# A graph network's last layers: the ball attention's projection and statistics computed inside the spline stage, its result passed on through DRAM

**Profiler page.** How to read it: one execution, slowest core, us unless ns; L and a number is a source line. 1 busy time by engine, 2 the same in 40 slices (tenths; PEclk the granted TensorE clock), 3 DMA queues, 4 the chain that set the end, 5 groups by cost and what they waited for, 6 DMA issues and landing times. The chain is left out here.

```text
span 3861.4 us, 60077 instructions
## 1 busy us (share of the span) xinstructions
PE 3054.3 (79%) x12447; PEld 2311.9 (60%) x12448; DVE 2123.0 (55%) x3972; ACT 1155.2 (30%) x2555; POOL 1133.6 (29%) x1249
## 2 busy tenths in 40 slices
PE   3755656554798869999997999999968877647978
PEld 1633333332455747777776888888857655534567
DVE  6355555556788254444522565566658865883231
ACT  1000000000787323333332000000029965643312
POOL 3155555552121010000001555555530003740023
PEclk9866676666899889999998999999989988978979
DMA  1577777774776010000001665666640000004144
GB/s 57 191 222 224 226 236 226 225 234 121 214 220 198 20 67 1 1 7 8 7 7 61 180 188 176 188 181 190 190 124 0 1 20 1 1 0 178 74 142 137
DMA packets 224544, 457.56 MB, mean 118 GB/s; under 512 B 30140, under 2 KB 113541, under 8 KB 223037
## 3 DMA queue, kind: packets, MB, share of 16 engines
q1 hardware_dynamic: 163390, 263.24, 21.4%
q0 software_dynamic: 61056, 193.06, 17.5%
HBM read 366.85 MB, written 90.33 MB: 118 GB/s over the span
## 5 line engine op out<-in xcount | busy, mean ns | idle before, releaser
L517 PE MATMUL bank<-scores_k,scores_hotT 128*128 x864 | 393.2, 602 | 300.3 <-DVE scores_hotT L547 178.7
L1650 PE MATMUL bank<-conv_w,conv_eT 128*128 128x256 f32 x2520 | 582.6, 381 | 0.0
L1650 PEld LDWEIGHTS bank<-conv_w,conv_eT 128*128 128x128 f32 x2520 | 482.2, 191 | 66.6
L1591 POOL DMA_INDIRECT conv_h<-table_h,conv_ix x424 | 410.6, 968 | 337.6 <-ACT conv_ix L1580 185.9
L517 PEld LDWEIGHTS bank<-scores_k,scores_hotT 128*128 128x128 f32 x864 | 228.5, 292 | 446.4 <-issue 413.8
L495 POOL DMA_INDIRECT x<-table_qv,scores_ix x324 | 306.4, 946 | 412.1 <-ACT scores_ix L485 311.7
L1387 ACT ACTIVATE area<-bank,nodes_bi,nodes_sc 128x320 f32<-128x320 f32 x320 | 197.5, 617 | 373.3 <-PE bank L1304 373.3
L485 ACT ACTIVATE scores_ix<-src 128x2 int32 x216 | 44.0, 203 | 773.9 <-DVE scores_qk L554 518.7
L1534 DVE SCALAR_TENSOR_TENSOR x<-bank,nodes_w,x 128x256 f32<-128x256 f32 x200 | 96.7, 484 | 319.7 <-PE bank L1313 319.7
L906 PE MATMUL bank<-attend_pv,attend_hot 128*128 128x260 f32 x864 | 238.7, 404 | 35.6 <-DVE attend_pv L887 16.2
L1580 ACT ACTIVATE conv_ix<-src 128x2 int32 x212 | 43.2, 204 | 717.5 <-issue 530.4
(11 more groups left out here) (438 smaller groups left out, 5392.8 us busy)
## 6 DMA issues: line engine op xcount, KB each, us to landing
conv_eT<-in_edges SPq DMA_DIRECT2D x212, 384.0 KB
attend_v<-edge_v SPq DMA_DIRECT2D x216, 256.0 KB, 3.0
edge_v<-x SPq DMA_DIRECT2D x162, 256.0 KB
edge_v<-scores_qv SPq DMA_DIRECT2D x54, 256.0 KB
hidden_rows<-rows SPq DMA_DIRECT2D x25, 512.0 KB, 4.3
top_wd<-in_top_wd SPq DMA_DIRECT2D x8, 1024.0 KB, 11.9
conv_h<-table_h,conv_ix POOLq DMA_INDIRECT x424
x<-in_x SPq DMA_DIRECT2D x2, 3200.0 KB, 13.0
```

What stands on the lines that cost most here:

```text
L517: mm = nc.tensor.matmul(banks[u % UN][:, g * F:(g + 1) * F], hotT[:, u % UN, g * P:(g + 1) * P], k[:, bass.ds(t, 1), :].rearrange("p t f - ...
L1591: nc.gpsimd.indirect_dma_start(out=h[:, u, g, :], out_offset=None, in_=m.d_h, in_offset=bass.IndirectOffsetOnAxis(ap=ix[:, u * G + g:u * G ...
L1650: mm = nc.tensor.matmul(banks[u][:, g * F:(g + 1) * F], eT[:, u, g, c], w[:, c], start=c == 0, stop=c == EC - 1)
```

**Old kernel.**

| | us |
|---|---|
| median of 3 runs | 3859.15 |
| lowest, highest | 3853.52, 3874.43 |
| profiled execution, its own time | 3863.13 |
| its span in the profile | 3861.4 |

**Reference program.**

```python
# x (3125 nodes, 256 features), 50000 edges, edge_attr (50000, 384)
x = x + gnn0(layernorm(x)) + mix0(x)
x = x + ffn0(layernorm(x))
xn = layernorm(x)
# L1 gnn: edge convolution, then splines of its sums
agg = segment_sum((edge_attr @ W_edge.T + b_edge) * (xn @ W_node.T + b_node)[src], dst)
sp = b_splines(agg)                            # 7 cubic bases per feature
g = silu(agg) @ base_weight.T + einsum('nik,oik->no', sp, spline_weight * scaler)
# L1 mix: attention on the Poincare ball, from the same xn
h = logmap0(proj(xn))                          # artanh(|xn|) / |xn| per row
h = relu(batchnorm(h @ w_qkv))                 # 768 channels, statistics over the nodes
t = logmap0(proj(proj(expmap0(h))))
cat = concat(t, pointwise(depthwise(t)))       # 1536 channels
q, k, v = split(logmap0(proj(proj(expmap0(cat)))))
out = einsum(einsum(v, relu(k)), relu(q)) / sum(v)
m = expmap0(conv(logmap0(expmap0(out))) + b_res)
x = x + g + m
x = x + top_expert(layernorm(x))
```

**Patch.** In the spline stage every tile now also scales and turns a tile of `m.rows` three tiles ahead, and projects two or three of the 60 pieces; ScalarE copies them into a staging buffer, VectorE takes their statistics, and SyncE writes them to DRAM in ten pieces of 320 nodes. The row norms are worked out from the variances that the last layer norm had found. The loops of ScalarE and VectorE are unrolled; ScalarE reads the turned sums from PSUM; TensorE's spline products of a tile stand two tiles behind. The ball stage reads the projection back in five chunks of 640 nodes. The weights of the spline stage and of the projection are loaded at the start of the edge convolution. The removed lines of `ball_attention` are those of the kernel above from the squares to the statistics. What else is left out in the diff: tile and semaphore declarations, and the chain of small operations on `[128, 25]` that turns norms into factors, which moves from one stage to the other.

```diff
@@ node_layers, VectorE @@
                                 moments(2, m.x[:, tiles(q)])
+                                c_(nc.vector.tensor_copy(m.last_var[:, tiles(q)], mv[:, 2, :, 1]))
@@ edge_convolution, SyncE @@
                 sp.dma_start(w[:], a["gnn1_wedge"]).then_inc(loaded, 16)
                 sp.dma_start(b[:], a["gnn1_bedge"]).then_inc(loaded, 16)
+                for to, x in ((m.base_w, "base_w"), (m.spline_w, "spline_w"), (m.scaler, "spline_scaler"), (m.ball_w, "ball_w")):
+                    sp.dma_start(to, a[x]).then_inc(later, 16)
...
+                sp.wait_ge(later, 64)
@@ spline_layer @@
-    assert NT % SETS == 1
+    UNITS = MT * NC
+    AHEAD = 3
-        wb = st.sb("wb", [P, FT, F])
-        ws = st.sb("ws", [P, FT, KS, F])
-        scaler = st.sb("scaler", [P, FT, F])
+        wb, ws, scaler, w = m.base_w, m.spline_w, m.scaler, m.ball_w
+        tT = m.area[:, 0:FT * NP].rearrange("p (f n) -> p f n", f=FT)
         knot = st.sb("knot", [P, KS + 2])
-        sT = st.sb("sT", [P, SETS, FT * P])
         base = st.sb("base", [P, SETS, FT, P])
-        near = st.sb("near", [P, SETS, KS, FT * P])
-        wide = st.sb("wide", [P, SETS, KS, FT * P])
+        near = st.sb("near", [P, 2, KS, FT * P])
+        wide = st.sb("wide", [P, 2, KS, FT * P])
         spl = st.sb("spl", [P, SETS, KS, FT * P])
+        hst = st.sb("hst", [P, 2, MT, CW])
+        stats = st.sb("stats", [P, MT, NC, 6])
...
+        def units(t):
+            return range(-(-UNITS * t // NT), -(-UNITS * (t + 1) // NT))
             def _(sp):
-                for to, x in ((wb, "base_w"), (ws, "spline_w"), (scaler, "spline_scaler")):
-                    sp.dma_start(to[:], a[x]).then_inc(loaded, 16)
-                sp.wait_ge(loaded, 48)
+                for n in range(NC):
+                    sp.wait_ge(h_kept, MT * (n + 1))
+                    sp.dma_start(m.d_t[:, :, n * CW:(n + 1) * CW], hst[:, n % 2]).then_inc(stored[n % 2], 16)
+                for u in range(2):
+                    sp.wait_ge(stored[u], 16 * (NC // 2))
...
+                def turn(t):
+                    if t >= 2:
+                        pe.wait_ge(copied, t - 1)
+                        pe.wait_ge(own_act, KS * (t - 1))
                     for f in range(FT):
+                        tr = nc.tensor.transpose(banks[t % 2][:, f * P:(f + 1) * P], m.sums[:, t, f * P:(f + 1) * P], m.ident[:])
                     tr.then_inc(turned, 1)
 
+                def products(t):
                     pe.wait_ge(bases, t + 1)
+                    if t >= 2:
+                        pe.wait_ge(added, t - 1)
+                    out = banks[2 + t % 2][:, 0:F]
                     for f in range(FT):
+                        nc.tensor.matmul(out, base[:, t % SETS, f], wb[:, f], start=f == 0, stop=False)
                     for f in range(FT):
                         for k in range(KS):
+                            mm = nc.tensor.matmul(out, spl[:, t % SETS, k, f * P:(f + 1) * P], ws[:, f, k],
                                                   start=False, stop=f == FT - 1 and k == KS - 1)
                     mm.then_inc(made, 1)
+                def turn_rows(t):
+                    pe.wait_ge(scaled, t + 1)
+                    if t:
+                        pe.wait_ge(tcopied, t)
+                    for f in range(FT):
+                        tr = nc.tensor.transpose(banks[4][:, f * P:(f + 1) * P], m.rows[:, t, f * P:(f + 1) * P], m.ident[:])
+                    tr.then_inc(tmade, 1)
+                def project(j):
+                    n, k = divmod(j, MT)
+                    pe.wait_ge(tcopied, -(-(n + 1) * CW // P))
+                    if j >= 3:
+                        pe.wait_ge(h_kept, j - 2)
+                    for f in range(FT):
+                        mm = nc.tensor.matmul(banks[5 + j % 3][:, 0:CW], w[:, f, k * P:(k + 1) * P], tT[:, f, n * CW:(n + 1) * CW],
+                                              start=f == 0, stop=f == FT - 1)
+                    mm.then_inc(h_made, 1)
+                turn(0)
+                for t in range(AHEAD):
+                    turn_rows(t)
+                for t in range(NT + 2):
+                    if t + 1 < NT:
+                        turn(t + 1)
+                    if t + AHEAD < NT:
+                        turn_rows(t + AHEAD)
+                    if t < NT:
+                        for j in units(t):
+                            project(j)
+                    if t >= 2:
+                        products(t - 2)
...
             @block.scalar
             def _(act):
+                act.wait_ge(norms, 1)
+                nc.scalar.activation(norm[:], norm[:], ACT.Sqrt).then_inc(norms, 1)
+                act.wait_ge(lns, 1)
+                nc.scalar.activation(f1[:], f1[:], ACT.Ln).then_inc(ln, 1)
+                def keep_rows(t):
+                    act.wait_ge(tmade, t + 1)
+                    nc.scalar.activation(tT[:, :, t * P:(t + 1) * P], banks[4][:, 0:F].rearrange("p (f n) -> p f n", f=FT),
+                                         ACT.Copy).then_inc(tcopied, 1)
+                def front(t):
+                    u = t % SETS
+                    act.wait_ge(turned, t + 1)
+                    if t >= SETS:
+                        act.wait_ge(made, t - SETS + 1)
+                    if t >= 2:
+                        act.wait_ge(bases, t - 1)
+                    sT = banks[t % 2][:, 0:FT * P]
+                    nc.scalar.activation(base[:, u].rearrange("p f n -> p (f n)"), sT, ACT.Silu).then_inc(copied, 1)
+                    for k in range(KS):
+                        nc.scalar.activation(near[:, t % 2, k], sT, ACT.Abs, scale=2.0, bias=knot[:, k:k + 1]).then_inc(own_act, 1)
+                def back(t):
+                    u = t % SETS
+                    act.wait_ge(own_act, t * KS + KS)
+                    if t >= 2:
+                        act.wait_ge(bases, t - 1)
+                    nc.scalar.activation(wide[:, t % 2], near[:, t % 2], ACT.Relu, scale=-1.0, bias=knot[:, KS:KS + 1]).then_inc(wides, 1)
+                    act.wait_ge(wides, t + 1)
+                    nc.scalar.activation(spl[:, u], wide[:, t % 2], ACT.Square).then_inc(squares, 1)
+                    nc.scalar.activation(near[:, t % 2], near[:, t % 2], ACT.Relu, scale=-1.0, bias=knot[:, KS + 1:KS + 2]).then_inc(nears, 1)
+                def keep_units(t):
+                    for j in units(t):
+                        n, k = divmod(j, MT)
+                        act.wait_ge(h_made, j + 1)
+                        if n >= 2:
+                            act.wait_ge(stored[n % 2], 16 * (n // 2))
+                            act.wait_ge(h_seen, j - 2 * MT + 1)
+                        nc.scalar.activation(hst[:, n % 2, k], banks[5 + j % 3][:, 0:CW], ACT.Copy).then_inc(h_kept, 1)
                 act.wait_ge(knots, 1)
+                front(0)
+                for t in range(AHEAD):
+                    keep_rows(t)
+                back(0)
+                for t in range(NT):
+                    if t + AHEAD < NT:
+                        keep_rows(t + AHEAD)
+                    if t + 1 < NT:
+                        front(t + 1)
+                    keep_units(t)
+                    if t + 1 < NT:
+                        back(t + 1)
...
             @block.vector
+                c(nc.vector.reciprocal(f2[:], m.last_var[:]))
+                c(nc.vector.scalar_tensor_tensor(norm[:], m.last_var[:], -LN_EPS, f2[:], ALU.add, ALU.mult))
+                nc.vector.tensor_scalar(norm[:], norm[:], float(F), 0.0, ALU.mult, ALU.max).then_inc(norms, 1)
...
+                def scale(t):
+                    nc.vector.tensor_scalar(m.rows[:, t], m.rows[:, t], f1[:, t:t + 1], None, ALU.mult).then_inc(scaled, 1)
+                for t in range(AHEAD + 1):
+                    scale(t)
+                c(nc.vector.tensor_scalar(scaler, scaler, 1.0 / 6.0, None, ALU.mult))
...
+                def compute(t):
+                    u, v = t % SETS, t % 2
+                    dve.wait_ge(squares, t + 1)
+                    c(nc.vector.tensor_tensor(spl[:, u], spl[:, u], wide[:, v], ALU.mult))
+                    dve.wait_ge(nears, t + 1)
+                    c(nc.vector.tensor_tensor(wide[:, v], near[:, t % 2], near[:, t % 2], ALU.mult))
+                    c(nc.vector.scalar_tensor_tensor(wide[:, v], wide[:, v], -4.0, near[:, t % 2], ALU.mult, ALU.mult))
+                    nc.vector.tensor_tensor(spl[:, u], spl[:, u], wide[:, v], ALU.add).then_inc(bases, 1)
+                def add(t):
+                    dve.wait_ge(made, t + 1)
+                    nc.vector.tensor_tensor(m.x[:, t], m.x[:, t], banks[2 + t % 2][:, 0:F], ALU.add).then_inc(added, 1)
+                def see(t):
+                    for j in units(t):
+                        n, k = divmod(j, MT)
+                        cols = CW if n < NC - 1 else N - (NC - 1) * CW
+                        dve.wait_ge(h_kept, j + 1)
```

(167 more changed lines are left out.)

25 lines of the change are left out of this document (removed).

**Effect.** Run time went up by 0.82%.

| | before | after |
|---|---|---|
| median, 10 runs each | 3860.77 us | 3891.87 us |
| lowest, highest | 3853.52, 3874.43 | 3880.55, 3910.58 |
| profiled execution, its span | 3863.13, 3861.4 | 3892.32, 3890.6 |
| first matmul of the convolution | 2105.9 | 2119.0 |
| spline stage starts | 2863.3 | 2870.4 |

The change is slower by 0.8%: ratio 1.0082, interval 1.0061 to 1.0103, 31 us. The spans differ by 29.2 us, and two rows of the table hold all of it: the spline stage starts 7.1 us later, and from there to the ball's first Relu 385.2 us pass instead of 363.1.

The account below looks back on a forecast made before the run. ScalarE bounded the spline stage before, TensorE was to bound it after. Opening -77, spline stage +18 and later convolution +13 gave -46 us, so 3813; 4 us for stalls made the forecast 3817 us, range 3788 to 3850.

Parts of the forecast that it names:

- The ball's opening: Ball stage before its first Relu: 94 us removed, about 17 us of reading back in its place, gain 77 us.
- The rate of 225 GB/s: Ball stage: rate taken from the convolution for reading back 1.97 MB plus some 0.9 MB of weights, 13 us.
- Work of a tile: Spline stage, per tile: TensorE 10.6 us, VectorE 10.1, ScalarE about 10, so TensorE takes over as the bound.
- 23 tiles at 10.7 us: Spline stage: some 23 full tiles take 246 us; start and tail about 40 more, making 286 us.
- 4 us more for stalls: Spline stage: allowance of 4 us for stalls between three nearly full engines, added after the sum of -46 us.
- the term: Spline stage's growth in the sum: 286 us, 18 us more than before, although a 9.77 us wait for weights goes.
- Weights ahead of the edges: SyncE's queue: 3.15 MB of weights before the first edge loads, at 236 GB/s, start the convolution 13 us later.
- The way to slower: Spline stage: engines above 90% busy, coupled through two buffers, wait for one another; 13.5 us a tile, 3885 us; slower 0.05.
- The clock: Spline stage, in the slower case: TensorE's clock stays near the 0.87 it had before the change.

**Why the prediction was wrong.**

The prediction was 3817 us, range 3788 to 3850, with 0.83 on faster; measured were 3891.9 us and 0.8% slower.

The main cause: a spline tile took 14.0 us instead of the predicted 10.7, though no engine had more work than predicted, because the engines waited for one another in two closed loops of waits, chains that come back to where they began. Both run through one wait. ScalarE begins tile t+1 by filling one of three buffers, and that buffer is free only when TensorE has ended the spline products of tile t-2, the last thing that TensorE does in round t. ScalarE works through its list in order, so behind this wait stand also its copies of the projected pieces, which free the banks for TensorE's next projection: wait 0.1, first part of the tile 2.8, first copy 0.6, projection 2.2, products 7.1, that is 12.8 us a tile. Where only one of the projected pieces had to wait for its bank the round was 11.7 us, and no round after the first two was shorter. In the other loop the row for the next projection is scaled by VectorE behind 8.2 us of basis work, which follows ScalarE's late start; TensorE waits for that row, and its projection and products stand behind: 28.8 us for two tiles of the change, and 27.8 us in the kernel in which only the copies stood ahead of the wait. ScalarE stood idle 117.8 us ahead of the first operation of a tile. With the copies and the scaling each moved ahead, the same buffers and the same work, this fell to 17.9 us, a tile took 10.1 us and the kernel was 2.0% faster than before. With only the copies ahead a tile took 13.1 us, with only the scaling ahead 13.3. With a fourth buffer, or with TensorE's products one tile earlier, it took 9.9 us.

Point by point:

- *The ball's opening, 94 us, is replaced by 17 us of reading back, gain 77.* Right: 94.1 became 14.8 us from the block's start to the first Relu, gain 79. The rate of 225 GB/s behind it was misread: the page has 222 to 236 GB/s at 193 to 870 us, a stage before the edge convolution, and the edge convolution itself moved 185 GB/s from 2120 to 2850 us. The window of the new opening shows 311 GB/s.
- *Work of a tile: TensorE 10.6, VectorE 10.1, ScalarE about 10; TensorE becomes the bound.* Right as work, and a little high: with the loops open tiles come at 9.5 us with two pieces and 10.6 with three, at 93 to 94% busy TensorE. Busy in the stage with both orders exchanged were TensorE 255.4 us, VectorE 250.1 and ScalarE 232.1, that is 10.2, 10.0 and 9.3 a tile.
- *So 23 tiles at 10.7 us take 246 us and the stage 286, with 4 us more for stalls.* This is the step that failed. It took the busiest engine's sum for the time of a tile. That holds only if no chain of waits that returns to itself is longer, and the waits were never followed round: tile t+1 to the products of t-2, their place in TensorE's order, and what stands behind ScalarE's wait. The stage took 367.8 us; the term was +18 and came to +100. With the loops open it took 270 to 278 us, less than the 286, and by the ratio of 0.9796 the kernel with both orders exchanged stands at some 3782 us, 35 below the forecast.
- *Weights ahead of the edges delay the convolution by 13 us.* Right in size: the first matmul came 13.2 us later, and with the loads put back to the start of the spline stage the kernel gained some 13 us. Its parts were otherwise, and that the figure came out so close is in part luck: the 13 us were 3.15 MB at 236 GB/s, but of the 13.2 us, 0.5 is a later start of the stage and 2.5 later issue, and the transfers ahead took the other 10.2, an estimate of 308 GB/s. The profiles show only 7.1 of it at the convolution's end, as the one of before had a 6 us longer convolution.
- *The way to slower: the engines wait for one another through two buffers, the clock stays at 0.87, 13.5 us a tile, 3885 us.* This is close to what came, 14.0 us and 3892, and it was given 0.05. It blamed two buffers; `near` and `wide`, which have two, stayed at two in every kernel that was faster than before, and the wait for the three of `base` and `spl`, with what stood behind it, closed the loops. The reason to doubt the sum was seen, and it was priced as an accident and not checked against the code.
- *The clock.* The granted clock of the stage was 0.89, and 0.96 to 0.97 with the loops open. After 3.70 us of idle time TensorE took 5.79 us for twelve projection matmuls, and the granted clock from there to their end (3083.0 to 3089.3 us) was 0.58, most of it at the lower of its two levels, 1.2 GHz; with both orders exchanged twelve took 3.40 us at a granted clock of 1.00. So the projection lengthened the very loop that made TensorE idle: 97.3 us of busy time instead of 72.4. It adds to the loops; it doesn't make them, for the round of 12.8 us had the projection at a granted clock of 1.00.

The Trainium skill, "Perfetto Trace Analysis", section "Optimization Strategy", says that a gap which repeats on the engine that should be full can mean too little memory for the next tile, and names the buffer count. The trace agrees: TensorE, the engine that should be full, stood idle 79 us ahead of the turned rows and the projection, ScalarE 117.8 us in 22 gaps ahead of the same Silu, and with a fourth buffer TensorE was busy 93% of the stage instead of 78%. Two exchanges of order did as much here, with no byte more. The Trainium skill, "TensorE: Matmul & The Clock Gate", section "What's actually happening", says that an idle TensorE falls to 1.2 GHz; the 5.79 and 3.40 us above agree, with granted clocks of 0.58 and 1.00, though not every pause of some 3 us did this, as the last rows below show.

**What to carry to other kernels.**

When work is put into a pipelined stage, sum each engine's work and then also follow the waits round: from each wait for a free buffer to the operation that frees it, to its place in that engine's order, to what that engine waits for, until the start is reached again. The sum round such a loop, divided by the tiles it spans, is a lower bound of the tile as much as the busiest engine is. Here the wait cost little in itself and much by what stood behind it in the same engine's list; copies that free another engine's banks and small operations that feed it belong ahead of it. And if a profile gives "issue" as the end of a long, regular idle time, look which operation elsewhere ends just before it.

**What the runs showed of the hardware that was not expected.**

The highest slice of the page before shows 236 GB/s over 96.5 us. In the kernel after, the DMA engines moved 364 GB/s in the 10 us from 2110 us, where the loads ahead of the edges run, and 311 GB/s in the ball's opening, where chunks of the projection come back:

```profile
2110.00:2120.00 10.00, 0.96 (x2) 0.83 (x3) 0.00 (x0) 0.00 (x0) 2.74 (x3) 0.50 0.95 364
```

An idle time of 3.06 us before the projection was followed by eight matmuls in 2.39 us in one tile, at a granted clock of 1.00, and another of 3.06 us by eight in 4.61 us, at 0.50, in the same kernel:

```profile
3099.67 2.39 PE L1758 MATMUL bank<-area,xT 128*128 128x320 f32 x8 [3.06 <-ACT spline_hst L1816]
...
3171.26 4.61 PE L1758 MATMUL bank<-area,xT 128*128 128x320 f32 x8 [3.06 <-ACT spline_hst L1816]
```

So two pauses of one length left TensorE at different levels of the clock; what set them apart these rows don't show.
